# Layer 0's quantised feed-forward: the range across partitions by TensorE transposes, and gate, up and product in one block

## What was changed

- The partition step of all five ranges is made by TensorE: the 128x1 column of partition maxima, broadcast to 128x128, is transposed into PSUM, and VectorE reduces it there. GpSimd no longer runs `partition_all_reduce`. Two of the small steps (LO, HI) are made for x alone.
- `product` is merged into the block of gate and up. Its up tiles lie in the space of xqT (groups 0 to 2), its counts in group 3 and in the row buffers; the first three up tiles are loaded back during the up parts. up's range is worked out before the last silu parts, and ScalarE counts up tiles 0 and 1 before silu's range is known.
- VectorE turns back up tiles 0, 1, 4 and 7 (before: 0, 3, 6 and 9).
- The first two row tiles of x are loaded at the end of the cross-attention, and the identity and a constant are kept from the attention on; some fills go from VectorE to GpSimd. Weights of gate and up lie on the other side of SBUF and are freed before `down0`.

```diff
+        self.right = right
+        self.wgu = right.sb("wgu", [P, 2, 2, DC, INTER], F16)
         self.wd = s.sb("wd", [P, 2, IT, D], F16)
+
+    def release_gate_and_up(self):
+
+        self.right.__exit__(None, None, None)
...
+    def mine_ends(self, nc):
+
+        nc.vector.tensor_reduce(self.mine[:, :], self.ends[:, :, :], AX.X, ALU.max).then_inc(self.step, 1)
+
+    def turn_ends(self, pe, place, ident):
+
+        pe.wait_ge(self.step, 1)
+        for n in range(2):
+            mm = pe.transpose(place[:, n, :], self.mine[:, n:n + 1].broadcast_to([P, P]), ident[:, :])
+        mm.then_inc(self.step, 1)
+
+    def parameters(self, nc, dve, place):
 
         step, t = self.step, self.tmp
-        nc.vector.tensor_reduce(self.mine[:, :], self.ends[:, :, :], AX.X, ALU.max).then_inc(step, 1)
         dve.wait_ge(step, 2)
-        nc.vector.tensor_scalar(self.all[:, :], self.all[:, :], 0.0, None, ALU.max).then_inc(step, 1)
+        nc.vector.tensor_reduce(self.all[:, :], place, AX.X, ALU.max).then_inc(step, 1)
...
-        nc.vector.tensor_scalar(self.get(self.LO), self.get(self.ZERO), -1.0, MAGIC, ALU.mult, ALU.add).then_inc(step, 1)
         nc.vector.tensor_scalar(self.get(self.MINUS_ZERO), self.get(self.ZERO), -1.0, None, ALU.mult).then_inc(step, 1)
-        dve.wait_ge(step, 10)
-        nc.vector.tensor_scalar(self.get(self.HI), self.get(self.LO), QMAX, None, ALU.add).then_inc(step, 1)
-
-    DONE = 11
-
-    def pool(self, nc, pool):
-        pool.wait_ge(self.step, 1)
-        nc.gpsimd.partition_all_reduce(self.all[:, :], self.mine[:, :], P, RMAX).then_inc(self.step, 1)
-
-
-def cross0(nc, x_in, ctx, x_out, w, k, xq, weights, first_blocks, block_turns):
+        if self.bounds:
+            nc.vector.tensor_scalar(self.get(self.LO), self.get(self.ZERO), -1.0, MAGIC, ALU.mult, ALU.add).then_inc(step, 1)
+            dve.wait_ge(step, 10)
+            nc.vector.tensor_scalar(self.get(self.HI), self.get(self.LO), QMAX, None, ALU.add).then_inc(step, 1)
+
+
+class FirstRows:
+
+
+    def __init__(self, s, keep):
+        self.xg = s.sb("xg", [P, 2, D])
+        self.loaded = [keep.sem(f"x_loaded{n}") for n in range(2)]
+
+    def load(self, sp, x, i):
+        sp.dma_start(self.xg[:, i % 2, :], rows(x, i)).then_inc(self.loaded[i % 2], 16)
...
+                for n in range(norm.copies):
+                    sp.wait_ge(norm.stored[n], 16)
+                for n in range(2):
+                    first_rows.load(sp, x_out, n)
                 norm.all_stored(sp, NT)
...
+                pe.wait_ge(blocks.whole_kept, blocks.banks_until(len(block_turns)))
+                xq.turn_ends(pe, all_ends(), ident)
...
-                xq.vector(nc, dve)
-                dve.wait_ge(xq.step, Quant.DONE)
+                xq.mine_ends(nc)
+                xq.parameters(nc, dve, all_ends())
+                dve.wait_ge(xq.step, xq.done)
...
+    AHEAD = 3
+    ident = base.ident
+    with Scope(nc, "f0x", side="right") as right, Scope(nc, "f0g") as s:
+        xqT = right.sb("xqT", [P, NG, 2, DC, D], F16)
...
+        def up_again(n):
+
+            return group_flat(n).bitcast(F32)
+
+        u_count = group_flat(NG - 1).bitcast(U16).rearrange("p (b n) -> p b n", b=2)
+        g_count = [a[:, :, :].rearrange("p a n -> p (a n)").bitcast(U16) for a in (xg, xr)]
+
+        def columns(turn):
+            g, n = divmod(turn - 1, NT // NG)
+            return g, slice(n * P, n * P + P)
+
+        def on_vector(it):
+
+            return it in (0, 1, 4, 7)
...
+                def load_up(it):
+                    r = tile_rows(it)
+                    sp.dma_start(up_again(it % AHEAD)[0:r, :], up_scratch[it, 0:r, :]).then_inc(up_in[it % AHEAD], 16)
 
                 for g in range(0, NG):
                     for it in range(IT):
@@ -1427,8 +1511,16 @@
                         sp.wait_ge(up_kept, g * IT + it + 3)
                         n = (g * IT + it) % RU
                         sp.dma_start(up_scratch[it, 0:r, bass.ds(g * D, D)], up[0:r, n, :]).then_inc(up_stored[n], 16)
+                        if g == NG - 1 and RU <= it < RU + AHEAD:
+                            u = g * IT + it - RU
+                            sp.wait_ge(up_stored[u % RU], 16 * (u // RU + 1))
+                            sp.wait_ge(up_done, IT * (it - RU + 1))
+                            load_up(it - RU)
                 for n in range(RU):
                     sp.wait_ge(up_stored[n], 16 * len(range(n, N, RU)))
+                for it in range(AHEAD, IT):
+                    sp.wait_ge(multiplied, it - AHEAD + 1)
+                    load_up(it)
...
+                            if m == 1 and g == 0 and it == 0:
+                                gq.turn_ends(pe, ends_of(0), ident)
+                uq.turn_ends(pe, ends_of(0), ident)
+                sq.turn_ends(pe, ends_of(1), ident)
+                oq.turn_ends(pe, ends_of(0), ident)
...
+                def count_whole_gate(it):
+                    r, n = tile_rows(it), it % 2
+                    if it >= 2:
+                        act.wait_ge(gi_ready, it - 1)
+                    nc.scalar.activation(g_count[n][0:r, :], whole_gate(it), ACT.Identity, bias=sq.get(sq.ZERO)[0:r],
+                                         scale=sq.get(sq.INV)[0:r]).then_inc(gi_counted, 1)
+
+                def count_whole_up(it):
+                    r, n = tile_rows(it), it % 2
+                    if it >= 2:
+                        wait_for_ups(act, it - 2)
+                    act.wait_ge(up_in[it % AHEAD], 16 * (it // AHEAD + 1))
+                    nc.scalar.activation(u_count[0:r, n, :], up_again(it % AHEAD)[0:r, :], ACT.Identity, bias=uq.get(uq.ZERO)[0:r],
+                                         scale=uq.get(uq.INV)[0:r]).then_inc(ui_counted, 1)
+
+                def whole_up(it):
+                    r, n = tile_rows(it), it % 2
+                    act.wait_ge(ui_counted, it + 1)
+                    nc.scalar.activation(up_again(it % AHEAD)[0:r, :], u_count[0:r, n, :], ACT.Identity, bias=uq.get(uq.MINUS_ZERO)[0:r]
+                                         ).then_inc(u_ready, 1)
+
+                act.wait_ge(up_done, N)
+                act.wait_ge(uq.step, Quant.READY)
+                count_whole_up(0)
+                count_whole_up(1)
+                act.wait_ge(sq.step, Quant.READY)
+                for it in range(IT):
+                    count_whole_gate(it)
+                    if it >= 2:
+                        count_whole_up(it)
+                    if not on_vector(it):
+                        whole_up(it)
...
                 SILU, LEAST = 2, 3
-                for u in range(N + LEAST):
-                    if u < N:
-                        up_range(u)
-                    if 0 <= u - SILU < N:
+                for u in range(N):
+                    up_range(u)
+                    if u - SILU >= 0:
                         silu(u - SILU)
-                    if 0 <= u - LEAST < N:
+                    if u - LEAST >= 0:
                         silu_least(u - LEAST)
                 dve.wait_ge(up_ends, N)
+                uq.mine_ends(nc)
+                silu(N - 2)
+                silu_least(N - 3)
+                uq.parameters(nc, dve, ends_of(0))
+                silu(N - 1)
+                silu_least(N - 2)
+                silu_least(N - 1)
                 dve.wait_ge(silu_ends, N)
-                uq.vector(nc, dve)
-                sq.vector(nc, dve)
-                dve.wait_ge(uq.step, Quant.DONE)
-                dve.wait_ge(sq.step, Quant.DONE)
+                sq.mine_ends(nc)
+                sq.parameters(nc, dve, ends_of(1))
+                dve.wait_ge(sq.step, 5)
+                dve.wait_ge(uq.step, 5)
+
+                def whole_up(it):
+                    r = tile_rows(it)
+                    dve.wait_ge(ui_counted, it + 1)
+                    nc.vector.tensor_scalar(up_again(it % AHEAD)[0:r, :], u_count[0:r, it % 2, :], uq.get(uq.ZERO)[0:r], None, ALU.subtract
+                                            ).then_inc(u_ready_dve, 1)
+
+                def multiply(it):
+
+                    r = tile_rows(it)
+                    dve.wait_ge(gi_ready, it + 1)
+                    wait_for_ups(dve, it)
+                    nc.vector.tensor_tensor_reduce(whole_gate(it), up_again(it % AHEAD)[0:r, :], whole_gate(it), 1.0, 0.0, ALU.mult, ALU.max,
+                                                   oq.ends[0:r, 0, bass.ds(it, 1)]).then_inc(multiplied, 1)
+
+                def product_least(it):
+                    r = tile_rows(it)
+                    dve.wait_ge(multiplied, it + 1)
+                    nc.vector.tensor_reduce(oq.ends[0:r, 1, bass.ds(it, 1)], whole_gate(it), AX.X, ALU.min, negate=True
+                                            ).then_inc(prod_ends, 1)
+
+                nc.vector.tensor_tensor(both[:, :], sq.get(0), uq.get(0), ALU.mult).then_inc(both_ready, 1)
+                whole_up(0)
+                whole_up(1)
```

(95 more changed lines are left out.)

159 lines of the change are left out of this document (31 added, 128 removed).

## What the kernel has to compute

```python
def act_qdq(x, bits=16):
    qmax = 2 ** bits - 1
    mn = jnp.minimum(jnp.min(x), 0.0)
    mx = jnp.maximum(jnp.max(x), 0.0)
    scale = jnp.maximum((mx - mn) / qmax, 1e-12)
    zp = jnp.clip(jnp.round(-mn / scale), 0, qmax)
    q = jnp.clip(jnp.round(x / scale) + zp, 0, qmax)
    return (q - zp) * scale

xq = act_qdq(x)
up = act_qdq(xq @ wu.T)            # wg, wu, wd: 4-bit block-quantised weights
gate = act_qdq(xq @ wg.T)
sig = fixed_qdq(sigmoid(gate), 1 / 65536)
gate = act_qdq(gate * sig)
o = act_qdq(gate * up)
x = layernorm(x + o @ wd.T)
```

## Where the time went without the edit

| stretch, us from the span's start | what runs | busy us: PE, DVE, ACT, POOL | granted clock |
|---|---|---|---|
| 700 to 717 | range of x, first rows of x rounded and transposed | 2.74, 9.44, 1.20, 0.37 | 0.50 |
| 780 to 847 | second part of the gate parts | 65.98, 38.66, 16.45, 0.00 | 1.00 |
| 847 to 857 | range of gate, first up parts | 7.44, 2.69, 4.28, 2.73 | 0.83 |
| 857 to 969 | up parts, sigmoid and gate product | 106.89, 104.06, 101.89, 31.57 | 1.00 |
| 969 to 984 | ranges of up and silu, start of the product block | 0.00, 6.70, 2.61, 0.73 | 0.50 |
| 984 to 1052 | product, tile by tile | 0.00, 54.70, 55.51, 30.84 | 0.50 |
| 1052 to 1064 | range of product, start of down | 2.67, 6.93, 5.53, 0.38 | 0.50 |

### One profiled run, no edit

The page is one execution under the profiler, slowest core; times in us unless marked ns, Lnnn a source line. Parts: engine busy times, 40 slices in busy tenths (PEclk is TensorE's granted clock), DMA queues, the critical chain, the costliest instruction groups (busy, mean ns, idle before and its releaser), DMA issues. The chain is left out here.

```text
span 1474.5 us, 34188 instructions; the slowest of 8 cores (1467.1 to 1474.5 us)
## 1 busy us (share of the span) xinstructions
PE 1123.6 (76%) x14792; PEld 680.2 (46%) x14792; DVE 1004.3 (68%) x1567; ACT 693.4 (47%) x1042; POOL 365.8 (25%) x268
## 2 busy tenths in 40 slices
PE   3788998854889899985599999920256998399957
PEld 1555555531566666664244434400034765133445
DVE  3777777761488778865676479968624999687733
ACT  2455555542456556643122289959424544134411
POOL 0554444541133223332000032224100021201100
PEclk9877778986699889986699999965577999659969
DMA  4111111002112121100210022235164575402010
GB/s 128 47 37 44 44 44 51 16 16 75 48 45 68 63 66 40 47 18 31 66 36 15 0 84 99 99 141 171 28 193 138 165 215 150 128 8 63 15 36 15
DMA packets 51154, 103.02 MB, mean 70 GB/s; under 512 B 7132, under 2 KB 10940, under 8 KB 49628
## 3 DMA queue, kind: packets, MB, share of 16 engines
q1 hardware_dynamic: 51004, 100.84, 21.5%
HBM read 78.54 MB, written 22.28 MB: 68 GB/s over the span
## 5 line engine op out<-in xcount | busy, mean ns | idle before, releaser
L1461 PE MATMUL f0g_ps_w<-f0g_xqT,f0w_wgu 128*128 128x512 f16 (+1 forms) x1056 | 234.6, 383 | 6.2 <-ACT f0g_up L1501 4.9
L1461 PEld LDWEIGHTS f0g_ps_w<-f0g_xqT,f0w_wgu 128*128 128x128 f16 (+1 forms) x1056 | 106.1, 101 | 130.4 <-ACT f0g_up L1501 7.3
L1331 POOL TENSOR_TENSOR c_pr<-c_pr,c_rs 128x1024 f32<-128x1024 f32 x32 | 60.5, 1910 | 187.7 <-DVE c_rs L1268 187.7
L1090 PE MATMUL c_ps_s<-c_kp,c_q 32*64 32x32 f32 x4096 | 81.2, 235 | 12.7 <-issue 12.6
L1090 PEld LDWEIGHTS c_ps_s<-c_kp,c_q 32*64 32x64 f32 x4096 | 76.2, 153 | 30.2 <-issue 30.1
L1195 ACT ACTIVATE c_pr<-c_dots 128x1024 f32<-128x1024 f32 x32 | 33.8, 1057 | 118.8 <-DVE c_dots L1258 118.8
L1805 PE MATMUL f0d_ps_y<-f0w_wd,f0d_op 128*128 128x512 f16 (+1 forms) x66 | 15.7, 403 | 95.1 <-DVE f0d_op L1819 95.1
L557 PE MATMUL a_ps_qkv<-a_w_all,a_xT 128*128 128x512 f16 (+1 forms) x384 | 74.3, 356 | 14.5 <-DVE a_xT L57 14.5
L1254 DVE TENSOR_REDUCE c_mx<-c_ps_s 128x32 f32<-128x1024 f32 x32 | 39.2, 1224 | 56.0 <-PE c_ps_s L1090 56.0
L1480 ACT ACTIVATE f_inner<-f0g_ps_w 128x512 f32<-128x512 f32 (+1 forms) x44 | 26.3, 597 | 90.8 <-PE f0g_ps_w L1461 90.8
L851 POOL TENSOR_TENSOR a_pr<-a_pr,a_rs 128x2048 f32<-128x2048 f32 x16 | 57.9, 3621 | 42.4 <-DVE a_rs L792 42.4
(11 more groups left out here) (351 smaller groups left out, 2770.1 us busy)
## 6 DMA issues: line engine op xcount, KB each, us to landing
up_scratch<-f0g_up SPq DMA_DIRECT2D x40, 256.0 KB, 2.0
f0p_up<-up_scratch SPq DMA_DIRECT2D x10, 1024.0 KB, 5.7
a_stage<-in_latent_q SPq DMA_DIRECT2D x8, 1024.0 KB, 8.5
a_stage<-in_latent_o SPq DMA_DIRECT2D x8, 1024.0 KB, 8.9
c_xt<-x_after SPq DMA_DIRECT2D x18, 256.0 KB, 3.1
c_ct<-in_ctx SPq DMA_DIRECT2D x18, 256.0 KB, 3.5
x_after<-c_xn SPq DMA_DIRECT2D x18, 256.0 KB, 2.5
a_xt<-in_x SPq DMA_DIRECT2D x16, 256.0 KB, 4.1
```

The costliest lines, as they stand in the source:

```text
L1090: mm = pe.matmul(ps_s[64 * u:64 * u + 64, r, n, :], q[part, turn % 2, 2 * n + u, :, :].rearrange("p h a -> p (h a)"), kp[part, turn % 2, a ...
L1331: nc.gpsimd.tensor_tensor(part, part, per_row(rs, g).unsqueeze(2).broadcast_to([P, 2 * SLOTS, SPAN]), ALU.mult).then_inc(probs_ready, 1)
L1461: mm = pe.matmul(ps_w[0:r, bank, :], wgu[:, a, m, c, it * P:it * P + r], xqT[:, b, c, bass.ds(g * D, D)], start=(c, a, b) == products[0], ...
```

## A guess before measuring

The prediction took each place where a range must be complete before the next work as a serial chain on the path to the end. Gains of 6.5 + 2 + 12 = 20.5 us gave 1465 us, range 1455 to 1477.

## On the chip

Change in run time: -1.0%.

The changed kernel takes 0.9896 of the time of the kernel before, 95% interval 0.985 to 0.9941. Beside it the kernel before had a median of 1481.54 us. A second set of runs of the same changed kernel gave 0.9885 (0.9854 to 0.9916). So it is about 1.1% faster, 16 us. The upper ends of both intervals stand for gains of 0.6 and 0.8%, so a gain of over 1% is the likeliest and not certain.

A forecast was written before the change was run, and what follows sets the result against it.

The forecast's parts named there:

- Range of x, predicted 6.5 us: From x's range to first rounding: with TensorE's partition step and rows already there, rounding starts near 704 instead of 710.73; 6.5 us.
- GpSimd changes over between the reduction and ordinary work, and that goes: At gate's range: GpSimd's idle time before 854.63, count ready near 850, is a changeover cost and disappears; 2 us counted.
- The partition step, taken as 1 us: At x's range: the partition step on TensorE, with the reduction from PSUM, was estimated at 1 us.
- the strongest way to the other side: Transposes and PSUM reads in VectorE's chain, ahead of the last silu parts, hold up all ranges; time near 1488 us.
- Range of gate, predicted 2 us: Behind gate's range: GpSimd's changeover idle goes; up parts are bound by PE and VectorE alike, so only 2 us counted.
- Product, predicted 12 us: Silu to product: first multiplication near 983, ScalarE loses a 3.05 us wait and two counts; range near 1040, 12 us less.
- The later stages keep their work: Stages behind the changed stretch were taken to keep their work, with no gain or loss in the sum.

## Review

### Why the prediction was right, and where its parts were off

The prediction gave 1465 us with a range of 1455 to 1477, faster by over 1% as the likeliest, from a sum of 20.5 us. The ratio of 0.9896 puts the changed kernel at 1466 us beside 1481.54 us, and the stretch that the change touches, from the range of x to the first down matmul, became 18.1 us shorter (360.6 to 342.5 us, mean of eight cores, twice each). That 1465 and 1466 lie so close is in part luck: the gain was 15 us by that ratio, not 20.5, and the median of the kernel before, with one run more, came out 3.6 us lower (1481.54 us) than the 1485.09 us that the prediction started from.

**The main cause.** The gain is made at the places where a range must be complete before the next work starts: GpSimd's idle time at its partition reductions goes, and so do the block start and the load ahead of the product. With GpSimd's `partition_all_reduce` put back in the changed kernel the stretch took 353.0 us (354.3 and 351.8), 10.6 us more than 342.5: 2.5 us at x, 3.5 from gate to silu, 4.3 from silu to the product's range. With the transposes alone in the kernel before it took 357.0 us, 3.6 us less than 360.6. The rest of the change without the transposes brings 7.6 us. Both together bring 18.1 us, 7 more than the sum of the two alone. Of these 7 us, 4 lie in the product: while it waits for a load and a block start, GpSimd's idle time is hidden behind them, and once they are gone it stands on the path. Another 2.3 us lie between gate and silu, where the two executions with GpSimd's reduction themselves differ by 2.4 us (131.0 and 128.6) and no cause is shown. Of the rest of the change only the loads ahead were taken out by themselves (1.6 us); the one block, the two counts made early and VectorE's choice of tiles were not told apart.

**Range of x, predicted 6.5 us.** The stage from VectorE's maxima to the first rounding went from 10.4 to 4.2 us, so 6.2 us. With GpSimd's reduction put back it takes 6.7 us, so 2.5 us come from the transposes and the rest from what was done beside them: rows there in time, fills moved off VectorE. The prediction named the load as what stood ahead of the first rounding; the load was 0.73 us of it, and VectorE's own fill of `inner` was 1.76 us. The step that was missed lies right behind: the same fill, given to GpSimd, runs beside the rounding and makes one step of it 2.16 us long instead of 0.55; first rounding to first gate matmul went from 11.4 to 13.1 us. The prediction read the move of the fill as free, and it gave back nearly all that it won. With the fill held back until five row tiles were rounded, that step took 0.55 us and the stage 12.0 us.

**GpSimd changes over between the reduction and ordinary work, and that goes.** This reading of the idle times was right. In every core of the four executions with GpSimd's reduction it idled 5.4 to 6.3 us before the reduction of x and 6.7 to 7.7 us between the reduction of gate and its next work, with no releaser shown, and neither idle time exists with the transposes. In the merged block it idled 6.9 to 8.7 us from the reduction of silu to the first product tile. Not every change costs this: a fill directly behind the reduction of x started after 2.9 us, with its block, and in the kernel before the reductions of gate and of the product, ahead of which GpSimd had been idle for 9.9 us and more, started within 0.4 us of VectorE's maxima. The Trainium skill, GPSIMD Engine Reference, section 2.1 Instruction dispatch, has a cost of about 6 us for the first call to a freshly loaded kernel, with no visible instruction. The idle times here agree in size; that a load of code fills them no row shows.

**The partition step, taken as 1 us.** On TensorE it takes 1.45 us from VectorE's maxima to the value for all partitions. At x, where GpSimd had just done ordinary work, that replaces 3.7 to 4.5 us. At the other ranges, where GpSimd had long been idle or had last made a reduction, it is longer than before, 1.30 us instead of 0.91 at gate, 1.45 instead of 0.90 at silu and 1.38 instead of 0.96 at the product; what the transposes gain at gate and silu is GpSimd's start behind them. So much, 0.4 to 0.6 us at a range, is what came of the slowdown that the prediction named as the strongest way to the other side, transposes and PSUM reads in VectorE's chain. The last of these steps is why the first down matmul comes 0.4 us later behind the product's range (9.4 to 9.7 us), which the sum left out.

**Range of gate, predicted 2 us.** The stage from gate's range to silu's went from 128.3 to 126.3 us, 2.0 us. It has two parts that the sum did not separate: the second up part is kept 6.4 us behind the range instead of 9.8, a gain of 3.4 us, and the early loads of 1 MB stand before the last stores, so that ScalarE waits up to 2.5 us for one of them. Without the loads ahead that stage takes 125.2 us. That the forecast of 2 us was met is thus the sum of two sizes that it did not have.

**Product, predicted 12 us.** From silu's range to the product's it went from 76.5 to 65.1 us, 11.4 us, and the first multiplication comes 8.7 us sooner behind silu's range (7.1 instead of 15.8 us, mean of the cores; 14.0 before on core 7, from which the prediction worked), where the prediction had 6. The reason given was only in part right: it named first GpSimd's late start, and that alone is worth 0.3 us here (76.2 us with the transposes alone), but 4.3 us in the merged block (69.3 us with GpSimd's reduction put back). The one block, the two early counts of 2.09 us and the load that is no longer waited for, which the prediction also named, had to come first; without the loads ahead the stage takes 68.0 us.

**"The later stages keep their work."** By the mean of the cores and two executions each, what is ahead took 689.8 us before and 691.9 changed, and what is behind 418.1 and 418.2. Single executions of one kernel differ by up to 4.5 us, so a change of one or two microseconds there can't be seen. The slowest core of the first pair of profiles shows a gain of 9.5 us only, and that of the second pair 17.2 us.

### What to carry to other kernels

Where GpSimd's custom reduction stands between two pieces of its ordinary work and the next engine waits for either, look for idle times of 5 to 8 us with no releaser, and whether they are hidden already: taken away alone they gave 3.6 us here, with the waits beside them gone 10.6 us. Where GpSimd had long been idle ahead of it, its reduction was 0.4 us quicker than the transposes, so count also what GpSimd has to do next. A prefetch in the queue of the last stores delayed them from 2.0 to 6.9 us here; put it where no one waits for the store. Price work given to GpSimd by what VectorE does at that moment, not by GpSimd's own idle time.

### What the runs showed of the hardware that had not been expected

- A fill of 32x2048 f32 on GpSimd (1.80 us) made a VectorE `tensor_scalar` of 128x512 f32 last 2.16 us instead of 0.55, and with the fill held back the step took 0.55 us. A multiplication of 2.29 us lasted 3.76 us while GpSimd worked on a gate tile; beside the multiplication before it, which took its 2.29 us, GpSimd's own tile took 4.18 us instead of 2.10. Such multiplications, of up to 4.15 us, are in the kernel before too. The Trainium skill, GPSIMD Engine Reference, section 1 Specifications, says that GpSimd shares its SBUF interfaces with VectorE, in contention with instructions in a two-port mode or with two SBUF inputs. The trace agrees with both cases as far as its times go; which mode the step ran in it does not show.
- In the cross-attention of layer 1 the granted clock of some cores drops to 0.5, the 1.2 GHz level, for more than 10 us while TensorE was busy before it (10.00 of 10 us) and during it (9.78 and 10.00). Windows of the changed kernel, core 1, where that stage took 140.2 us, and then core 6, where it took 129.6 us:

```profile
1334.00:1344.00 10.00, 10.00 (x36) 4.01 (x34) 7.19 (x11) 4.38 (x8) 3.26 (x2) 1.00 0.00 1
1344.00:1354.00 10.00, 9.78 (x18) 2.67 (x18) 7.07 (x18) 3.44 (x8) 1.86 (x1) 0.61 0.01 2
1354.00:1364.00 10.00, 10.00 (x28) 4.98 (x27) 4.45 (x6) 3.31 (x7) 0.00 (x0) 0.54 0.00 0
1364.00:1374.00 10.00, 8.99 (x38) 4.18 (x37) 8.95 (x22) 4.17 (x7) 2.64 (x2) 1.00 0.16 53
```

```profile
1340.00:1350.00 10.00, 9.80 (x41) 4.56 (x40) 9.46 (x19) 5.29 (x14) 0.21 (x1) 1.00 0.01 2
1350.00:1360.00 10.00, 8.92 (x32) 3.72 (x32) 8.93 (x22) 3.57 (x6) 2.65 (x2) 1.00 0.17 53
```

The stage took over 136 us on 2 and 3 of 8 cores in the two executions of the kernel before, and on 5 and 2 in those of the changed one. What decides which core it meets was not found; such cores take some 7 us longer, and it is one reason why the ratio of this change is known less well than its stretch.
